# Row-layout stages and inner linear products between the dense products of a graph network, with paced scatters

**Profile.** The page is one execution under the profiler, slowest core; times in us unless marked ns, Lnnn a source line. Parts: engine busy times, 40 slices in busy tenths (PEclk is TensorE's granted clock), DMA queues, the critical chain, the costliest instruction groups (busy, mean ns, idle before and its releaser), DMA issues. The chain is left out here.

```text
span 4775.4 us, 74665 instructions
## 1 busy us (share of the span) xinstructions
PE 3626.9 (76%) x24908; PEld 2721.8 (57%) x24908; DVE 2155.3 (45%) x6059; ACT 981.2 (21%) x2519; POOL 2456.6 (51%) x2510
## 2 busy tenths in 40 slices
PE   0007887554789997999539997899846898989898
PEld 0005665433566664777327774577635777777776
DVE  6533343432134546778485553200143444444445
ACT  0004444222510003000210001000123333333331
POOL 4777777775003334333263336544327777777750
PEclk9999988777889997999759998899967899999999
DMA  9999999875449996788829992466323676767675
GB/s 372 366 364 349 358 346 334 285 270 188 175 150 358 341 346 207 281 281 282 297 63 360 368 354 88 138 204 203 117 88 99 238 256 236 265 237 268 237 245 179
DMA packets 307303, 1216.94 MB, mean 255 GB/s; under 512 B 86273, under 2 KB 98851, under 8 KB 290811
## 3 DMA queue, kind: packets, MB, share of 16 engines
q1 hardware_dynamic: 143852, 708.79, 41.7%
q10 hardware_dynamic: 83343, 449.86, 25.4%
q0 software_dynamic: 79872, 55.32, 4.9%
HBM read 958.11 MB, written 337.54 MB: 271 GB/s over the span
## 5 line engine op out<-in xcount | busy, mean ns | idle before, releaser
L435 PE MATMUL PS<-PAN,HH 125*128 125x375 bf16 (+1 forms) x10000 | 1773.7, 299 | 610.9 <-DMA PAN<-counts 608.0
L659 POOL DMA_INDIRECT shares<-dst_f,spare x832 | 820.1, 986 | 1441.1 <-DMA shares<-dst_f,spare 978.4
L435 PEld LDWEIGHTS PS<-PAN,HH 125*128 125x128 bf16 x10000 | 975.7, 98 | 993.9 <-DMA PAN<-counts 476.1
L435 PE MATMUL PS<-PAN,XP 125*128 125x375 bf16 (+1 forms) x5000 | 1086.3, 299 | 0.0
L369 POOL DMA_INDIRECT PAN<-table,src_i x832 | 816.4, 981 | 386.5 <-issue 271.6
L635 POOL DMA_INDIRECT counts<-val_slot,idx_slot x832 | 807.3, 970 | 347.4 <-issue 323.9
L435 PEld LDWEIGHTS PS<-PAN,XP 125*128 125x128 bf16 x5000 | 489.5, 98 | 193.2 <-issue 7.2
L562 ACT ACTIVATE X<-PS 125x625 bf16<-125x625 bf16 x500 | 338.4, 697 | 519.9 <-PE PS L445 513.0
L901 DVE TENSOR_REDUCE SSB<-PAN 125x3125 bf16 x100 | 332.6, 3399 | 72.3 <-DMA PAN<-counts 72.2
L1098 ACT ACTIVATE BB<-PAN,ew 128x128 f32<-128x128 f32 x832 | 254.1, 388 | 419.1 <-DMA PAN<-table,src_i 419.1
L745 DVE SCALAR_TENSOR_TENSOR BB<-BB 128x255 bf16<-128x255 f32 x312 | 135.4, 485 | 418.3 <-DMA BB<-share_rows 418.0
(11 more groups left out here) (247 smaller groups left out, 3291.9 us busy)
## 6 DMA issues: line engine op xcount, KB each, us to landing
PAN<-counts SPq DMA_DIRECT2D x300, 800.0 KB
counts<-SSB ACTq DMA_DIRECT2D x10, 8000.0 KB, 35.9
shares<-SSB SPq DMA_DIRECT2D x50, 1600.0 KB
PAN<-counts ACTq DMA_DIRECT2D x100, 800.0 KB
shares<-blank ACTq DMA_DIRECT2D x25, 3200.0 KB, 22.7
XP<-shares SPq DMA_DIRECT2D x50, 1600.0 KB
PAN<-shares SPq DMA_DIRECT2D x50, 1600.0 KB
turned<-X ACTq DMA_DIRECT2D x100, 781.2 KB
```

The lines of the kernel that those rows point to most:

```text
L435: last = nc.tensor.matmul(dense_ps[b][h], xpart[part][0:TN, s * SUBJ + j, :], (turned_tile if scales else panel)[u % NPAN] [0:TN, j, lo:lo ...
L659: nc.gpsimd.indirect_dma_start(out=shares_flat, out_offset=bass.IndirectOffsetOnAxis(ap=share_at[:, t:t + 1], axis=0), in_=share[:, t:t + ...
```

**Starting point.**

| what | value |
|---|---|
| median of 3 timed runs | 4774.95 us (4774.01 to 4776.64) |
| profiled execution: own time, span | 4777.32 us, 4775.4 us |
| busy, share of the span | TensorE 76%, VectorE 45%, ScalarE 21%, GpSimd 51% |
| mean granted TensorE clock | 0.903 |
| DMA moved | 1216.94 MB, mean 255 GB/s |

**Computes.**

```python
x = _layernorm(x + L0(x, edges))   # three rounds: z = h + segment_sum(h[src], dst);
                                   #   relu(bn(z @ W1 + b1)) @ W2 + b2, then relu(bn(.)) after rounds 0 and 1;
                                   #   the last round's rows are divided by their length
x = _layernorm(x + L1(x, edges))   # mean of x[dst] over src, relu(agg @ W1.T + b1) @ W2.T + b2
x = _layernorm(x + L2(x, edges))   # relu(bn(mean(x[src]) @ W_l.T + b_l + x @ W_r.T)) + x
x = _layernorm(x + L3(x, edges))   # feat = relu(x @ W_pool + b_pool); segment_max of w * feat[src];
                                   #   h = relu(unit rows of x @ W1_self + neigh @ W1_neigh + b1);
                                   #   weighted segment mean of h[src]; relu(h @ W2_self + neigh2 @ W2_neigh + b2)
```

**Patch.** The first linear layer behind each of products two to five moves into the product: `pe_dense` issues it for chunk c - 1 among the panels of chunk c, into PSUM of its own. The rows for products two and three are turned among the panels of the first chunk. The stages behind products three, four and five are computed in the row layout: the second linear layer, the residual (its three parts against an identity) and the bias (three parts) accumulate in the rows' PSUM, ScalarE normalises, VectorE measures and splits, one block after the other. The weight scatters wait for a panel count from the second product on and are three in flight. The biases come as one row, the stored rows of x once more as rows.

```diff
+        def pe_dense(pe, n, lin, terms, ready, taken=None, degrees=False, scales=False, own=True, rows=None):
+            taken = (dense_taken, NBLK * n + 1) if taken is None else taken
+            uses = 2 * NSUB // NPAN
+            def linear(c):
+                pe.wait_ge(ready[0], ready[1] + c + 1)
+                pe.wait_ge(lin_taken, NBLK * lin + c + 2)
+                for k, (w, src) in enumerate(terms):
+                    for lo, hi in ((0, 512), (512, BLK)):
+                        last = nc.tensor.matmul(lin_ps[:, lo:hi], wt[w], src[:, c * BLK + lo:c * BLK + hi],
+                                                start=(k == 0), stop=(k == len(terms) - 1))
+                last.then_inc(lin_full, 1)
+            for c in range(NBLK):
+                b = c % 2
+                if scales:
+                    pe.wait_ge(scale_diag, c + 1)
+                    pe.wait_ge(scale_kept, c + 2)
+                    for h, (lo, w) in enumerate(((0, HALF), (HALF, BLK - HALF))):
+                        last = nc.tensor.matmul(degree_ps[h], ones[0:TN, :], SS[b][0:TN, lo:lo + w],
+                                                start=True, stop=True)
+                    last.then_inc(scale_full, 1)
+                    pe.wait_ge(yT_kept, c + 1)
+                else:
+                    pe.wait_ge(taken[0], taken[1] + c)
+                for s in range(NSUB):
+                    u = c * NSUB + s
+                    if rows is not None and not c:
+                        for r in {0: (0, 1), NSUB - 1: ()}.get(s, (s + 1,)):
+                            pe_row(pe, rows, r // 2, r % 2)
+                        if s == NSUB - 1:
+                            pe.wait_ge(rows_staged, NBLK * (rows + 1) + 2)
+                    if degrees and s == (1 if c else NSUB - 1):
+                        pe.wait_ge(in_diag, c + 1)
+                        pe.wait_ge(in_kept, c + 2)
+                        for h, (lo, w) in enumerate(((0, HALF), (HALF, BLK - HALF))):
+                            last = nc.tensor.matmul(degree_ps[h], ones[0:TN, :],
+                                                    AA[0:TN, 5000 + b * BLK + lo:5000 + b * BLK + lo + w],
+                                                    start=True, stop=True)
+                        last.then_inc(in_full, 1)
+                    if s == 3 and c:
+                        linear(c - 1)
+                    pe.wait_ge(xp_ready, NBLK * n + s + 1)
+                    pe.wait_ge(panel_in[u % NPAN], 16 * (uses * (NBLK // 2) * n + u // NPAN + 1))
+                    for j in range(SUBJ):
                         for part in range(3):
-                            last = nc.tensor.matmul(
-                                dense_ps[b][h][:, lo:lo + TN],
-                                xpart[part][0:TN, bass.ds(i * (2 * TPB) + (b * TPB + t), 1), :]
-                                .rearrange("p a f -> p (a f)"),
-                                ident_h[0:TN, 0:TN], start=False, stop=(part == 2 and t in (2, 4)))
-                    if own:
-                        last.then_inc(dense_full, 1)
+                            for h, (lo, w) in enumerate(((0, HALF), (HALF, BLK - HALF))):
+                                last = nc.tensor.matmul(dense_ps[b][h], xpart[part][0:TN, s * SUBJ + j, :],
+                                                        (turned_tile if scales else panel)[u % NPAN][0:TN, j, lo:lo + w],
+                                                        start=(s == 0 and j == 0 and part == 0),
+                                                        stop=(not own and s == NSUB - 1 and j == SUBJ - 1
+                                                              and part == 2))
+                    last.then_inc(panel_used, 1)
+                if own:
+                    add_own(dense_ps[b], lambda t: slice(c * TPB + t, c * TPB + t + 1)).then_inc(dense_full, 1)
+            linear(NBLK - 1)
+            pe.wait_ge(lin_taken, NBLK * (lin + 1) + 2)
+        def act_linear_chunk(act, lin, c, func, bias, dst):
+            act.wait_ge(lin_full, NBLK * lin + c + 1)
+            nc.scalar.activation(dst[:, c * BLK:(c + 1) * BLK], lin_ps, func, bias=vec[bias]).then_inc(lin_taken, 1)
...
                 if n == 1:
                     keep_degrees(act, c)
+                if c:
+                    act_linear_chunk(act, 2 * n, c - 1, ACT.Identity, f"L0_b1_{n}", A)
                 keep_dense(act, n, c // 2, c % 2)
                 if n == 1 and c == 0:
+                    act.wait_ge(xp_ready, 2 * NBLK)
+                    act.dma_start(bias_raw, a["bias_rows"]).then_inc(bias_in, 16)
                     act.wait_ge(unit_rows, 1)
                     act.dma_start(share_rows[0:1, 128:128 + EP].rearrange("o (g e) -> (o g) e", g=G),
                                   unit_w).then_inc(share_rows_out, 16)
                 blank_slices(act, ZEROS_AT[f"dense{n}"][c])
+                if n == 2 and c == 0:
+                    act.wait_ge(xp_ready, 3 * NBLK)
+                    act.dma_start(BB[:, :], a["x_rows"]).then_inc(x_rows_in, 16)
...
                 for t in range(g * GT, (g + 1) * GT):
-                    if t > 1:
-                        pool.wait_ge(shares_out[t % 2], 16 * (t // 2))
+                    if t > 2:
+                        pool.wait_ge(shares_out[t % 3], 16 * (t // 3))
                     if t >= late:
                         pool.wait_ge(panel_used, NPAN + 3 * NBLK * NSUB + (t - late) * 2 * NBLK * NSUB // (T - late))
+                    else:
+                        pool.wait_ge(panel_used, NPAN + NBLK * NSUB + NSUB + t * (2 * NBLK - 1) * NSUB // late)
                     nc.gpsimd.indirect_dma_start(
                         out=shares_flat, out_offset=bass.IndirectOffsetOnAxis(ap=share_at[:, t:t + 1], axis=0),
-                        in_=share[:, t:t + 1], in_offset=None).then_inc(shares_out[t % 2], 16)
+                        in_=share[:, t:t + 1], in_offset=None).then_inc(shares_out[t % 3], 16)
...
+        def sum_panel(dve, c, p):
+            u = c * NSUB + p
+            dve.wait_ge(panel_in[u % NPAN], 16 * (50 + u // NPAN + 1))
+            nc.vector.tensor_reduce(out=sums[:, c, p * SUBJ:(p + 1) * SUBJ],
+                                    in_=panel[u % NPAN][0:TN, :, 0:BLK], axis=AX.X, op=ALU.add
+                                    ).then_inc(panel_summed, 1)
+        def dve_split_and_sum(dve):
+            for u in range(NTURN):
+                dve.wait_ge(turned_out[u], 16 * NBLK * NSUB // NTURN)
+            for c in range(NBLK):
+                dve_split_block(dve, 1, c // 2, c % 2)
+                if c > 1:
+                    sum_panel(dve, 0, c - 2)
...
+        def add_bias(to, which):
+            for p in range(3):
+                last = nc.tensor.matmul(to, ones_h[0:1, 0:TN], bias_parts[p][:, which * D:(which + 1) * D],
+                                        start=False, stop=(p == 2))
+            return last
+        def add_rows(to, eye, tile):
+            for p in range(3):
+                nc.tensor.matmul(to, eye[0:TN, 0:TN], xpart[p][0:TN, tile, :], start=False, stop=False)
+        def y_tile(c, t):
+            return row_ps[c % 2][0:TN, t * 128:(t + 1) * 128]
+        def node_cols(c, t):
+            return slice((c * TPB + t) * TN, (c * TPB + t + 1) * TN)
+        def pe_back(pe, s, c, ps, free):
+            pe.wait_ge(y_normed, NBLK * s + c + 1)
+            if free:
+                pe.wait_ge(y_kept, free)
+            for t in range(TPB):
+                last = nc.tensor.transpose(ps[:, t, :], ST[c % 2][0:TN, t, :], ident[0:TN, 0:TN])
+            last.then_inc(y_back, 1)
+        def pe_unit_rows(pe):
+            def rows(c):
+                pe.wait_ge(aff_done, 2 * NBLK + c + 1)
+                if c > 1:
+                    pe.wait_ge(y_summed, c - 1)
+                for t in range(TPB):
+                    nc.tensor.matmul(y_tile(c, t), A[:, node_cols(c, t)], wt["L0_W2_2"], start=True, stop=False)
+                    last = add_bias(y_tile(c, t), 0)
+                last.then_inc(y_made, 1)
+            pe.wait_ge(bias_split, 4)
+            rows(0)
+            rows(1)
+            for c in range(NBLK):
+                pe_back(pe, 0, c, back_ps[c % 2], max(c - 1, 0))
+                if c + 2 < NBLK:
+                    rows(c + 2)
+            pe.wait_ge(y_kept, NBLK)
...
+        def pe_mean_rows(pe):
+            def rows(c):
+                pe.wait_ge(lin_taken, 5 * NBLK + c + 3)
+                if c > 1:
+                    pe.wait_ge(y_normed, NBLK + c - 1)
+                for t in range(TPB):
+                    nc.tensor.matmul(y_tile(c, t), A[:, node_cols(c, t)], wt["L1_W2"], start=True, stop=False)
+                    add_rows(y_tile(c, t), ident_h, c * TPB + t)
+                    last = add_bias(y_tile(c, t), 1)
+                last.then_inc(y_made, 1)
...
+        def pe_pool_rows(pe):
+            def rows(c):
```

(202 more changed lines are left out.)

387 lines of the change are left out of this document (221 added, 166 removed).

**After the run.** The edit saved 1.5% of the run time.

The changed kernel takes 4701.31 us (median of 7 runs, 4686.07 to 4714.01) against 4774.55 us before: ratio 0.9848, 95% interval 0.983 to 0.9865, 73 us less. The profiled execution has its own time of 4707.94 us and a span of 4706.2 us.

A forecast was written before the change was run, and what follows sets the result against it. Products were taken at TensorE's rate, the row stages between at their busiest engine's work per block, scatters off the path and the closing stage unchanged: 4775 - 258 removed from stretches + 78 added to products = 4595 us, range 4535 to 4665.

The forecast's parts named there:

- What was taken from the first two stretches, 20 and 34 us: Ahead of products two and three: turning row blocks beforehand and the linear product go, removing 20 and 34 us.
- about 20 had been put for each: Ahead of products two and three: turning all ten row blocks before the first panel, about 20 us each, removed.
- 2.4 us a block: Behind products two and three: the linear product as a ping-pong with ScalarE, about 2.4 us a block, removed.
- What was added to the products, 78 us: Inside the dense products: linear layers, turned rows (11 us twice) and interleaved VectorE splits (8 us) add 78 us together.
- a linear layer costs TensorE about 1.1 us a block and term: Inside products: ten linear blocks at full clock, 1.1 us each a term; 11 us in three products, 22 in the last.
- its busiest engine has about 7.3 us a block, so 90 us are left of 209: Stretch behind product three: linear, length and row normalisation become one pipeline at its busiest engine's pace, leaving 90 of 209 us.
- the same step for the fifth stretch, 74 of 120 us: Ahead of the gathers: VectorE keeps about 5.5 us a block, leaving 74 of 120 us, with the final block's store, 6 us.
- only VectorE's work was counted, 5.2 us a block: Stretch behind product four: VectorE loses addition, normalising and a split step, keeps about 5.2 us a block; 64 of 103 us left.
- scatters would be left over and make the kernel slower: After product five: 100 to 150 remaining scatters delay gathers 200 to 300 us, giving 4850 us; chance of slower 0.05.
- The squares, said to disappear from the third stretch: Stretch behind product three: ten reciprocals of 4 us and the squares were to disappear.
- The forecast's sum: All five stretches, ahead of products two to five and the gathers: 20 + 34 + 119 + 39 + 46 = 258 us removed.

**Why the prediction was right in direction and wrong in size.**

Forecast were 4595 us, 4535 to 4665; measured 4701 us, 73 us less than before where 180 had been forecast. The main cause of the gain is that the stretches between the dense products became 121 us shorter, against 71 us more in the products. The main cause of its being small is that the new row stages behind the third and fifth product run as loops of waits: with two steps of each in another order and the same work, the kernel took 4621.9 us, 79 us less again.

- What was taken from the first two stretches, 20 and 34 us, came out as 34 and 38 us: right, a little low. With the rows turned ahead of the products again the stretches were 23.5 and 22.9 us longer, where about 20 had been put for each. The other 10 us of the first were not forecast: TensorE waited 7.7 us there for the input of its degree matmuls (2.5 us), and these now stand behind nine panels of the product. In the second the moved linear layer gave at most 15 us (77.0 before, 61.7 with the rows turned ahead again), where 2.4 us a block would have been 24.
- What was added to the products, 78 us, measured 71: 6, 36, 10 and 19 us for 15, 30, 11 and 22. That a linear layer costs TensorE about 1.1 us a block and term is right: 10 and 19.4 us for ten and twenty in products four and five.
- The step that failed is "its busiest engine has about 7.3 us a block, so 90 us are left of 209", and the same step for the fifth stretch, 74 of 120 us. A stage takes the time of its busiest engine only if the orders of the engines' programs let it. Behind the third product TensorE turned a block back before it made the rows of the next but one, and ScalarE waited for those before it normalised: 12.45 us a block, 158 us in all. With TensorE's two steps exchanged a block took 7.07 us and the stretch 115.8 us, so that the 7.3 us were a fair reading of the work, and 42 us of the error were the loop.
- A second wait in that stretch was put at nothing: the forecast had 73 us for ten blocks and 17 for start and end. ScalarE's program waits for a write of blanks and issues ten more before it takes the root for the batch norm, and is idle for 25.5 us in front of it; VectorE waits 24.2 us of them with the variance ready. The first block was normalised only 46.4 us into the stretch. This is as long in the reordered kernel, so it accounts for most of the 26 us between 115.8 and 90. What it would give to move these writes was not tried.
- Behind the fifth, VectorE computed coefficients only after it had taken pooled rows that TensorE makes last: 133 us, longer than the 121 us before; with the two exchanged, 94 us, of which some came with TensorE's clock (0.93 of full speed in the middle of the stretch, against 0.71). The 74 us were not reached even so: TensorE, and not VectorE with its 5.5 us a block, is the busiest engine there, 48.83 of 50 us.
- Behind the fourth product only VectorE's work was counted, 5.2 us a block. TensorE has 35 matmuls and five transposes there, counting the two passes of each float32 product as one matmul, and was busy 60.00 of 60 us at 1.2 GHz: 8.67 us a block, 94 us instead of 64. With one part instead of three for bias and residual a block took 6.54 us and the stretch 73 us. The clock is part of it: in an execution that stayed at 2.4 GHz for the first 18 us of this stretch, the same block took TensorE 5.1 us.
- Not forecast: the first product ended 18 us sooner. Edges that write nothing now write to places 64 bytes apart (32 elements of bfloat16) in the spare part of the count matrix, and no longer to neighbouring ones. With those places alone put back, VectorE waited 35.9 us for the last scatters instead of 19.8, and the kernel took 4717.2 us, 16 us more.
- That scatters would be left over and make the kernel slower didn't come: the last one starts at 3339 us, before the fifth product ends at 3341. Their pace had no part in the gain that these runs show: without it and with two in flight the kernel took 4689.4 us, with intervals that overlap, and 49 scatters left over at the end of the fifth product did not hold the gathers back.
- The squares, said to disappear from the third stretch, moved: in the row layout ScalarE spends 13.1 us on them.

The forecast's sum was thus 137 us too large in what the stretches give (258 for 121): 66 us behind the third product, 30 behind the fourth and 59 behind the fifth, less 18 in the first two. The first product (18 us) and the products' smaller cost (7 us) made part of that good, which with 4 us between the profiled executions and the medians leaves the 107 us by which the gain was missed. That the kernel came as near as it did owes those 18 us to a change that the forecast didn't count.

**What to carry to other kernels.**

A pipeline over several engines is sized twice: once by the busiest engine, and once by following one block round the engines in the order of their programs; where an engine's program has a wait for block c + 1 or c + 2 ahead of the last step of block c, the works of two engines add up. DMAs that an engine issues stand in its program as well, and what is behind them waits for them (25 us of ScalarE here). Exchanging two steps in two places was worth more here (79 us) than the whole change (73 us). Small matmuls for biases and residuals are counted at the clock that the stretch really has, and a stage moved into rows is checked for TensorE as well as for VectorE.

**What the hardware showed beyond that.**

- TensorE's clock did not follow its busy time alone. Behind the fourth product it was busy for 60.00 of 60 us and the granted clock stayed at 0.50, 1.2 GHz; behind the fifth, in the reordered kernel, it was busy for 48.83 of 50 us and the mean clock was 0.93. The same fourth stretch took 94 us in three of the profiled kernels, with the clock at 1.2 GHz for 92 us in one piece, and 87 us in three others, with 72 to 75 us. In one of these it was busy for 14.69 of 16 us at 2.4 GHz, and the clock fell all the same. The Trainium skill, "TensorE: Matmul & The Clock Gate", Part 1 (What's actually happening), says that the gate has a half and a full level and follows how busy TensorE has been: the two levels agree with these traces, the second statement alone does not explain a busy TensorE at the lower one. Why the clock stayed there in the fourth stretch was not tried.
- Scattered elements of 2 bytes landed later at neighbouring places: the wait for the last scatters was 36.6 and 35.9 us in the two kernels with neighbours and 19.8 or 19.9 us in the six with 64 bytes from one to the next. The two kinds of places also begin at different offsets, which was not tried apart. The Trainium skill, "DMA: Bandwidth & Descriptors", Specifications, says that transfers below 512 B are done as read-modify-write; that is a possible reason, and no run here shows that step itself.
